# Four stacked attention layers: query products for four tiles on both row halves, and a transposed piece copied by ScalarE between two rectifier halves

## The chip, the cores and the metric

The kernel runs on one core of a Trainium2 chip, as one program in one launch. The metric is the device time of a whole execution in microseconds. The engines are named as in the profile: PE is TensorE's matmuls and PEld its weight loads, DVE is VectorE, ACT is ScalarE, POOL is GpSimd, SP is SyncE, which issues the transfers.

## The reference

Eight graphs of 2048 nodes with 64 features pass through four layers, each a dense 2048 x 2048 attention with an edge mask, a residual and a layer norm. The change lies in layer 2, which has four heads:

```
# --- layer 2 ---
v = einsum('bnd,hdo->bhno', x, Wv) + bv
q = einsum('bnd,hdo->bhno', x, Wq) + bq
k = einsum('bnd,hdo->bhno', x, Wk) + bk
scores = einsum('bhno,bhmo->bhnm', q, k) / sqrt(64)
scores = leaky_relu(scores, 0.2)
scores = scores + -1e10 * (1 - edge)
prop   = softmax(scores, axis=-1)
out    = mean over heads of (prop @ v)
x      = layernorm(x + leaky_relu(out, 0.2))
```

## The kernel before

Everything is float32. The graphs go in pairs, and there are four pairs. For each pair the program runs four stages in turn: layer 0 (`Rows(q, False)`), layer 1 (`Columns(q, False)`), layer 2 (`Rows(q, True)`, called the heads stage below) and layer 3 (`Columns(q, True)`). Only the heads stage is touched. It has 2 graphs x 4 heads x 16 row tiles = 128 tiles, each a tile of 128 rows by 2048 columns, so 512 tiles in the whole run. Every engine has a program of its own, written out by hand in order; semaphores tie them together, and no scheduler reorders anything.

In tile n the engines do this, each in this order:

- TensorE: operands of the next stage, where one is due (`side`); in every second tile of heads 0 to 2 one query product (L710), which makes 256 columns of the next head's query; the scores of tile n+2 (L698), in two halves of 1024 columns, each half two products with 64 rows of contraction that lie on the two row halves of the array (rows 0 to 63 and 64 to 127); the 16 transposes of tile n's probabilities (L722), in four pieces of four (called c0 to c3), each into one 512-column bank of PSUM; in every eighth tile a fold (L748); and half of the product of an earlier pair of tiles (L736).
- ScalarE: copy of a finished product (L838, in even tiles), copy of the query with its bias (L848), the leaky rectifier of tile n+2 (L809) in two halves, each behind its half of the scores; copy of piece c1 from PSUM to `turned` (L829); the exponential of tile n+1 (L818).
- VectorE: copies of pieces c0, c2 and c3 (L909); the mask and minimum of tile n+2 (L898) in two halves; in every eighth tile the mix of a fold (L923 to L931); and the layer norm of an earlier stage where it is due (`finish_vector`).

The pieces share a ring of `TURN = 3` banks with the query products, the folds and the side operands. The list `order` in `Rows.table` says in which order they take a bank, and a taker waits until the third one before it has been copied out. Where nothing else lies between, the fourth piece of a tile therefore takes the bank of the first:

```
for g, (key, reader) in enumerate(order):
    self.at[key] = T0 + (g % TURN) * BANK
    self.freed[key] = order[g - TURN][1] if g >= TURN else None
```

The banks of the scores are apart from the ring: the scores of a tile go to the four banks at `S0`, and each half waits for the rectifier of the tile before it.

Of the kernel before, what the change touches and what calls it, by code (L numbers as in the profile page):

```python
# [27 lines left out]
def build(nc, x, adj, w0, w0_t, a0, gamma, beta, w1, w1_t, b1, a1, ba1, a2, ba2,  # L28
# [10 lines left out]
    with ctx:  # L39
# [558 lines left out]

        class Rows:

            def __init__(self, q, heads):
                self.q, self.heads = q, heads
                self.k0 = q * PAIR + (4 if heads else 0)
                self.used_before = q * (12 * T) + (4 * T if heads else 0)
                self.stage = T * (HEADS if heads else 1)
                self.steps = 2 * self.stage
                self.n0 = q * (2 * T * (1 + HEADS)) + (2 * T if heads else 0)
                self.p0 = self.n0 // 2
                self.g0 = self.n0 // FOLD
                self.s0 = q * (2 * HEADS * T)  # L610
                self.u0 = q * (2 * (HEADS - 1) * 8)
                self.by_act = (1,) if heads else (1, 3)
                self.by_dve = (0, 2, 3) if heads else (0, 2)
                before = q * (2 * T * (2 + HEADS)) + (4 * T if heads else 0)
                self.act0 = before
                self.dve0 = 4 * self.n0 - before
                self.table()
# [8 lines left out]
            def evacuated(self, n, c):  # L626

                act = c in self.by_act
                mine = [k for k in range(4) if (k in self.by_act) == act]
# [3 lines left out]
            def query_count(self, p):  # L633

                s, pl = p * 2 // self.stage, p % (self.stage // 2)
                return self.u0 + s * ((HEADS - 1) * 8) + pl + 1

            def has_query(self, p):
                return self.heads and p % (self.stage // 2) < T * (HEADS - 1) // 2

            def table(self):
# [3 lines left out]
                for n in range(self.steps):  # L645
# [7 lines left out]
                    if n % 2 == 1 and self.has_query(n // 2):  # L653
                        order.append((("query", n // 2), (u_out, self.query_count(n // 2))))
                    for c in range(4):
# [23 lines left out]
        def rows_tensor(pe, r):  # L679
            heads, n0, p0 = r.heads, r.n0, r.p0  # L680

            def scores(n):
# [4 lines left out]
                if t % 2 == 0 and head > 0:  # L687
                    pe.wait_ge(u_out, r.query_count(s * (r.stage // 2) + (head - 1) * 8 + t // 2))
# [13 lines left out]
            def next_query(p):  # L702

                if not r.has_query(p):
                    return
                s, pl = p * 2 // r.stage, p % (r.stage // 2)
                head, q = pl // 8 + 1, pl % 8
                at = r.await_bank(pe, ("query", p))
                cols = slice(q * 2 * P, (q + 1) * 2 * P)
                pe.matmul(ps[:, at:at + 2 * P], mix_sb[0:D, head, :], feat_t[0:D, s, cols],  # L710
                          start=True, stop=True).then_inc(u_made, 1)

            def transposes(n):
# [4 lines left out]
                for c in range(4):  # L718
                    at = r.await_bank(pe, ("turn", n, c))
                    for u in range(4):  # L720
                        j = 4 * c + u
# [45 lines left out]
            def tile(n):  # L767
                r.side(side_tensor, pe, n, 0)
                if n % 2 == 1:
                    next_query(n // 2)  # L770
# [12 lines left out]
        def rows_scalar(act, r):  # L783
            heads, n0, p0 = r.heads, r.n0, r.p0

            def leaky(n):
# [4 lines left out]
                if not heads:  # L791
# [3 lines left out]
                    if n >= SLOTS:  # L795
                        act.wait_ge(r_turned, (n0 + n - SLOTS) * 4 + 4)
# [5 lines left out]
                if t == 0 and head == 0:  # L802
                    act.wait_ge(*out_by_unit[r.k0 + s, 4])
                for hf in range(2):
                    if n >= SLOTS:
                        act.wait_ge(r_turned, (n0 + n - SLOTS) * 4 + 2 + 2 * hf)
# [15 lines left out]
            def evacuate(n, c):  # L822

                at = r.at[("turn", n, c)]
                act.wait_ge(r_turned, (n0 + n) * 4 + c + 1)
# [3 lines left out]
                act.activation(turned[:, p % 2, 4 * c:4 * c + 4, (n % 2) * P:(n % 2 + 1) * P],  # L829
                               ps[:, at:at + BANK].rearrange("p (a b) -> p a b", a=4),  # L830
# [10 lines left out]
            def copy_query(p):  # L841
                if not r.has_query(p):
                    return
                pl = p % (r.stage // 2)
                head, q = pl // 8 + 1, pl % 8
                at = r.at[("query", p)]
                act.wait_ge(u_made, r.query_count(p))
                act.activation(query[:, head % 2, q * 2 * P:(q + 1) * 2 * P], ps[:, at:at + 2 * P],  # L848
                               ACT.Identity, bias=query_bias[:, head:head + 1]).then_inc(u_out, 1)
# [8 lines left out]
            def tile(n, lead_next):  # L858
# [3 lines left out]
                if n % 2 == 1:  # L862
                    copy_query(n // 2)
# [3 lines left out]
                leaky(n + 2)  # L867
                for c in r.by_act:
                    evacuate(n, c)
# [5 lines left out]
        def rows_vector(dve, r):  # L875
# [26 lines left out]
            def evacuate(n, c):  # L902

                at = r.at[("turn", n, c)]
                dve.wait_ge(r_turned, (n0 + n) * 4 + c + 1)
# [3 lines left out]
                dve.tensor_copy(turned[:, p % 2, 4 * c:4 * c + 4, (n % 2) * P:(n % 2 + 1) * P],  # L909
                                ps[:, at:at + BANK].rearrange("p (a b) -> p a b", a=4)).then_inc(r_evac_dve, 1)  # L910
# [35 lines left out]
            def tile(n):  # L946
                r.side(side_vector, dve, n, 0)
                for c in range(4):
                    if c not in r.by_act:
                        evacuate(n, c)  # L950
# [124 lines left out]
        def columns_scalar(act, r):  # L1075
# [17 lines left out]
            def recip(n):  # L1093
# [7 lines left out]
                else:  # L1101
                    act.wait_ge(r_turned, (r.rows_before - 2 + n) * 4)
# [231 lines left out]
```

## Time and profile before

| | |
|---|---|
| time, median of 3 runs (lowest to highest) | 5871.78 us (5869.8 to 5875.55) |
| the profiled execution's own time | 5874.21 us |
| its span, first to last instruction | 5872.4 us |
| PE busy | 5247.7 us, 89% |
| ACT busy | 4566.8 us, 78% |
| DVE busy | 4520.0 us, 77% |

Busy shares are means over all stages. A matmul in float32 appears in the trace as two records of PE, so a count of 384 means 192 instructions of the program. Times within the span are counted from its start. The first heads stage lies from about 425 to 1246 us, and the other three follow at 1883, 3337 and 4791 us.

### The profile page before, as it was taken

The page shows a single profiled execution, that of the slowest core. Times are in us where ns is not written, and L with a number is a line of the kernel's source. Part 1 is how long each engine was busy: PE and PEld are TensorE (multiplying, and loading weights), DVE is VectorE, ACT ScalarE, POOL GpSimd, SP SyncE. Part 2 cuts the span into 40 slices and gives each one's busy share as a digit, 9 for nine tenths or more (in the row PEclk, how much of TensorE's full clock was granted, in tenths as well). Part 3 has the DMA queues.
Part 4 walks back from the last instruction along what each step waited for, and adds up shares of the span by engine and source line. Part 5 has one row for each costly group of instructions (what it writes and reads, how often), then busy time and mean ns, then how long its engine had stood idle before and what let it go on. Part 6 is the DMA issues. An engine that isn't in the chain of part 4 may idle for free. (4 is left out here: it accounts for less than half of the span.)

```text
span 5872.4 us, 91036 instructions
## 1 busy us (share of the span) xinstructions
PE 5247.7 (89%) x36652; PEld 3136.3 (53%) x36652; DVE 4520.0 (77%) x7116; ACT 4566.8 (78%) x4831; POOL 24.1 (0%) x16
## 2 busy tenths in 40 slices
PE   6789999987778999998777899999887789999987
PEld 5446666543544666654354466665435446666542
DVE  6877777778877777777888777777788877777778
ACT  6777777778878777777887878777788787777777
POOL 0000000000000000000000000000000000000000
PEclk9999999999989999999998999999999899999999
DMA  4200000000410000000041000000005100000000
GB/s 156 87 1 1 1 1 1 1 1 22 155 69 1 1 1 1 1 1 1 22 166 57 1 1 1 1 1 1 1 22 180 44 1 1 1 1 1 1 1 8
DMA packets 55395, 149.23 MB, mean 25 GB/s; under 512 B 38208, under 2 KB 38592, under 8 KB 38592
## 3 DMA queue, kind: packets, MB, share of 16 engines
q1 hardware_dynamic: 54976, 143.41, 7.1%
q8 instruction: 292, 4.78, 0.3%
q14 instruction: 127, 1.04, 0.1%
HBM read 139.20 MB, written 4.19 MB: 24 GB/s over the span
## 5 line engine op out<-in xcount | busy, mean ns | idle before, releaser
L909 DVE COPY turned<-ps 128x512 f32<-128x512 f32 x1792 | 1186.5, 688 | 780.6 <-PE ps L722 778.0
L722 PE MATMUL ps<-ident,probs 128*128 128x128 f32 x10240 | 1373.3, 283 | 197.7 <-ACT probs L818 97.4
L722 PEld LDWEIGHTS ps<-ident,probs 128*128 128x128 f32 x10240 | 1116.4, 142 | 747.2 <-issue 400.1
L809 ACT ACTIVATE probs<-ps,head_bias 128x1024 f32<-128x1024 f32 x1024 | 1088.7, 1113 | 487.6 <-PE ps L698 487.5
L818 ACT ACTIVATE probs<-probs,lowest 128x2048 f32<-128x2048 f32 x640 | 1287.9, 2012 | 0.6 <-DVE lowest L888 0.6
L736 PE MATMUL ps<-turned,nodes 128*64 128x256 f32 x10240 | 1263.5, 390 | 2.2 <-ACT turned L829 2.2
L698 PE MATMUL ps<-feat_t,query 64*128 64x512 f32 x4096 | 1122.5, 616 | 4.0 <-DVE lowest L1182 2.6
L736 PEld LDWEIGHTS ps<-turned,nodes 128*64 128x64 f32 x10240 | 688.8, 138 | 391.7 <-issue 79.7
L898 DVE CUSTOM_DVE_ANT_0 probs<-probs,mask,lowest 128x1024 f32<-128x1024 f32 x512 | 657.7, 1284 | 76.0 <-DVE lowest L898 2.5
L698 PEld LDWEIGHTS ps<-feat_t,query 64*128 64x128 f32 x4096 | 435.8, 187 | 382.1 <-issue 358.3
L898 DVE CUSTOM_DVE_ANT_0 probs<-probs,mask 128x1024 f32<-128x1024 f32 x512 | 622.5, 1216 | 5.3 <-ACT probs L809 5.3
L1040 PE MATMUL ps<-turned,v_norm 128*64 128x512 f32 x2048 | 555.4, 668 | 65.7 <-DVE v_norm L1153 58.0
L1013 PE MATMUL ps<-ident_b,mask 128*128 128x128 fp8e5 x4096 | 330.7, 231 | 252.8 <-DVE turned L1166 191.9
L1114 ACT ACTIVATE turned<-turned,lowest 128x2048 f32<-128x2048 f32 x256 | 509.9, 1992 | 49.3 <-DVE lowest L1182 49.2
L829 ACT ACTIVATE turned<-ps 128x512 f32<-128x512 f32 x768 | 451.5, 599 | 101.3 <-PE ps L722 101.1
L1013 PEld LDWEIGHTS ps<-ident_b,mask 128*128 128x128 fp8e5 x4096 | 251.3, 103 | 485.0 <-DVE turned L1166 323.1
L1166 DVE SCALAR_TENSOR_TENSOR turned<-ps,less_beta,probs 128x1024 f32<-128x1024 f32 x256 | 316.8, 1279 | 105.0 <-PE ps L1024 98.0
L1182 DVE CUSTOM_DVE_ANT_0 turned<-ps,turned,lowest 128x1024 f32<-128x1024 f32 x256 | 328.7, 1284 | 38.2 <-DVE lowest L1182 1.5
L1182 DVE CUSTOM_DVE_ANT_0 turned<-ps,turned 128x1024 f32<-128x1024 f32 x256 | 311.5, 1217 | 7.5 <-PE ps L1013 6.5
L888 DVE CUSTOM_DVE_ANT_0 probs<-probs,mask 128x2048 f32<-128x2048 f32 x128 | 292.6, 2286 | 7.5 <-ACT probs L799 6.6
L1090 ACT ACTIVATE turned<-query,row_bias 128x2048 f32<-128x2048 f32 x128 | 255.2, 1994 | 52.9 <-PE ps L1040 42.5
L1040 PEld LDWEIGHTS ps<-turned,v_norm 128*64 128x64 f32 x2048 | 135.7, 148 | 279.0 <-issue 188.7
(131 smaller groups left out, 3913.9 us busy)
## 6 DMA issues: line engine op xcount, KB each, us to landing
adj_in<-in_adj SPq DMA_DIRECT2D x128, 1024.0 KB, 4.8
nodes<-in_x SPq DMA_DIRECT2D x8, 512.0 KB, 4.0
out<-tmp_a SPq DMA_DIRECT2D x8, 512.0 KB, 3.9
wv_sb<-in_wv SPq DMA_DIRECT2D x2, 64.0 KB, 2.1
probs<-in_wq_t SPq DMA_DIRECT2D x2, 64.0 KB, 2.3
probs<-in_wk_t SPq DMA_DIRECT2D x2, 64.0 KB, 2.5
probs<-in_bv SPq DMA_DIRECT2D x1, 128.0 KB, 3.1
w_sb<-in_w SPq DMA_DIRECT2D x2, 32.0 KB, 2.0
```

Of the source, the lines that this page charges most:

```text
L698: mm = pe.matmul(ps[:, S0 + col:S0 + col + BANK], query[rows, head % 2, t * P:(t + 1) * P], feat_t[rows, s, col:col + BANK], start=True, s ...
L722: mm = pe.transpose(ps[:, at + u * P:at + (u + 1) * P], probs[:, r.slot(n), j * P:(j + 1) * P], ident[:])
L736: mm = pe.matmul(ps[half:half + D, O0:O0 + 2 * P], nodes[:, s, j, :], turned[:, p % 2, j, :], start=(j < 2), stop=(j >= T - 2))
L809: act.activation(probs[:, r.slot(n), cols], ps[:, S0 + hf * HALF:S0 + (hf + 1) * HALF], ACT.Prelu, bias=head_bias[:, s, t, head:head + 1], ...
L818: act.activation(probs[:, r.slot(n), :], probs[:, r.slot(n), :], ACT.Exp, bias=lowest[:, n % SLOTS, 1:2], scale=-1.0, accum_out=denom[:, t ...
L829: act.activation(turned[:, p % 2, 4 * c:4 * c + 4, (n % 2) * P:(n % 2 + 1) * P], ps[:, at:at + BANK].rearrange("p (a b) -> p a b", a=4), A ...
L898: dve.tensor_tensor_reduce(row, row, mask[:, s, t, hf * HALF:(hf + 1) * HALF], GROW, first, ALU.add, ALU.min, lowest[:, n % SLOTS, hf:hf + ...
L909: dve.tensor_copy(turned[:, p % 2, 4 * c:4 * c + 4, (n % 2) * P:(n % 2 + 1) * P], ps[:, at:at + BANK].rearrange("p (a b) -> p a b", a=4)). ...
L1013: mm = pe.matmul(ps[:, at + u * P:at + (u + 1) * P], mask_f[:, s, hf * 8 + u, t * P:(t + 1) * P], ident_b[:], start=(u % 4 == 0), stop=(u ...
L1040: mm = pe.matmul(ps[up * D:(up + 1) * D, C0 + bank * BANK:C0 + (bank + 1) * BANK], v_norm[:, n % GROUP, :], probs_t[:, n % GROUP, q * BANK ...
L1114: act.activation(probs_t[:, n % GROUP, :], probs_t[:, n % GROUP, :], ACT.Exp, bias=lowest[:, n % 2, 1:2], scale=-1.0, accum_out=denom[:, n ...
L1182: dve.tensor_tensor_reduce(dst, ps[:, at:at + HALF], dst, GROW, first, ALU.add, ALU.min, lowest[:, n % 2, hf:hf + 1]).then_inc(c_used, 1)
```

## The change

Two edits, both in the heads stage alone.

1. Query products. A product of the query was issued in each odd tile of heads 0 to 2, on row half 0 alone. Now two are issued together in each tile with n % 4 = 1, the first on row half 0 and the second on row half 1 (`mix_sb` and `feat_t` hold the same data on both halves), into two banks of the ring. ScalarE copies both there, one behind the other. There are as many products and copies as before: 192.
2. The piece that ScalarE copies is c0 in place of c1, and it copies it between the two halves of the rectifier of tile n+2 instead of behind both. VectorE copies c1, c2 and c3 in place of c0, c2 and c3.

```
         class Rows:
...
-                self.by_act = (1,) if heads else (1, 3)
-                self.by_dve = (0, 2, 3) if heads else (0, 2)
+        BY_ACT = {False: (1, 3), True: (0,)}
+        BY_DVE = {False: (0, 2), True: (1, 2, 3)}
...
-                    if n % 2 == 1 and self.has_query(n // 2):
-                        order.append((("query", n // 2), (u_out, self.query_count(n // 2))))
+                    if self.quad_of(n) is not None:
+                        for up in range(2):
+                            order.append((("query", n // GROUP, up), (u_out, self.query_count(n // GROUP, up))))
...
+            def quad_of(self, n):
+
+                if not self.heads or n % GROUP != 1 or n % self.stage >= T * (HEADS - 1):
+                    return None
+                return n // GROUP
...
-                at = r.await_bank(pe, ("query", p))
-                cols = slice(q * 2 * P, (q + 1) * 2 * P)
-                pe.matmul(ps[:, at:at + 2 * P], mix_sb[0:D, head, :], feat_t[0:D, s, cols],
-                          start=True, stop=True).then_inc(u_made, 1)
+                ats = [r.await_bank(pe, ("query", m, up)) for up in range(2)]
+                for up in range(2):
+                    rows = slice(up * D, (up + 1) * D)
+                    cols = slice((t + 2 * up) * P, (t + 2 * up + 2) * P)
+                    pe.matmul(ps[:, ats[up]:ats[up] + 2 * P], mix_sb[rows, head + 1, :], feat_t[rows, s, cols],
+                              start=True, stop=True).then_inc(u_made, 1)
...
-                if n % 2 == 1:
-                    copy_query(n // 2)
+                copy_query(n)
...
-                leaky(n + 2)
-                for c in r.by_act:
-                    evacuate(n, c)
+                if heads:
+                    leaky(n + 2, (0,))
+                    for c in r.by_act:
+                        evacuate(n, c)
+                    leaky(n + 2, (1,))
+                else:
+                    leaky(n + 2)
+                    for c in r.by_act:
+                        evacuate(n, c)
```

The other lines of the diff write the counts of the semaphores in terms of these tables, with the same values outside the heads stage.

On TensorE, at the start of tile 41 of the first heads stage, one query product (L710) stood before the four score products (L698). Before:

```order
L710 MATMUL ps<-feat_t,mix_sb 128x256 [waits r_evac_act]
L698 MATMUL ps<-feat_t,query 128x512 [waits r_leaky]
L698 MATMUL ps<-feat_t,query 128x512
L698 MATMUL ps<-feat_t,query 128x512 [waits r_leaky]
L698 MATMUL ps<-feat_t,query 128x512
```

In the same tile of the changed kernel (the query product is now L730, the scores are L716):

```order
L730 MATMUL ps<-feat_t,mix_sb 128x256 [waits r_evac_dve]
L730 MATMUL ps<-feat_t,mix_sb 128x256
L716 MATMUL ps<-feat_t,query 128x512 [waits r_leaky]
L716 MATMUL ps<-feat_t,query 128x512
L716 MATMUL ps<-feat_t,query 128x512 [waits r_leaky]
L716 MATMUL ps<-feat_t,query 128x512
```

A second product has joined the first, and tile 43, which had one, has none.

Right behind these rows stand the transposes of the tile (L722), whose four pieces each wait for a bank, and the product (L736). Before:

```order
L722 MATMUL ps<-ident,probs 128x128 [waits r_evac_dve,r_probs]
L722 MATMUL ps<-ident,probs 128x128 x3
L722 MATMUL ps<-ident,probs 128x128 [waits r_evac_dve]
L722 MATMUL ps<-ident,probs 128x128 x3
L722 MATMUL ps<-ident,probs 128x128 [waits u_out]
L722 MATMUL ps<-ident,probs 128x128 x3
L722 MATMUL ps<-ident,probs 128x128 [waits r_evac_dve]
L722 MATMUL ps<-ident,probs 128x128 x3
L736 MATMUL ps<-turned,nodes 64x256 x8
```

Now (transposes L742, product L756):

```order
L742 MATMUL ps<-ident,probs 128x128 [waits r_evac_dve,r_probs]
L742 MATMUL ps<-ident,probs 128x128 x3
L742 MATMUL ps<-ident,probs 128x128 [waits u_out]
L742 MATMUL ps<-ident,probs 128x128 x3
L742 MATMUL ps<-ident,probs 128x128 [waits u_out]
L742 MATMUL ps<-ident,probs 128x128 x3
L742 MATMUL ps<-ident,probs 128x128 [waits r_evac_act]
L742 MATMUL ps<-ident,probs 128x128 x3
L756 MATMUL ps<-turned,nodes 64x256 x8
```

The last piece, c3, waits for ScalarE's copy of c0 where it waited for VectorE's, and in this tile two pieces instead of one wait for a query's copy.

On ScalarE, in the same tile, the query's copy (L848), both halves of the rectifier (L809), the copy of a piece (L829), the exponential (L818) and, in the next tile, the product's copy (L838) and the rectifier. Before:

```order
L848 ACTIVATE query<-ps,query_bias 128x256 [waits u_made]
L809 ACTIVATE probs<-ps,head_bias 128x1024 [waits r_scores,r_turned] x2
L829 ACTIVATE turned<-ps 128x4x128 [waits r_turned]
L818 ACTIVATE probs,denom<-probs,lowest 128x2048 [waits r_masked]
L838 ACTIVATE folded_in<-ps 128x256 [waits r_product]
L809 ACTIVATE probs<-ps,head_bias 128x1024 [waits r_scores,r_turned] x2
```

Now (L870, L828, L849, L837, L858):

```order
L870 ACTIVATE query<-ps,query_bias 128x256 [waits u_made] x2
L828 ACTIVATE probs<-ps,head_bias 128x1024 [waits r_scores,r_turned]
L849 ACTIVATE turned<-ps 128x4x128 [waits r_turned]
L828 ACTIVATE probs<-ps,head_bias 128x1024 [waits r_scores,r_turned]
L837 ACTIVATE probs,denom<-probs,lowest 128x2048 [waits r_masked]
L858 ACTIVATE folded_in<-ps 128x256 [waits r_product]
```

The piece's copy has moved between the two halves of the rectifier, and the second half now stands behind a wait for the transposes of the same tile.

## Rows read from the trace of the kernel before

**Rows 1.** The page, parts 1 and 2: busy time by engine; the granted clock.

```profile
PE 5247.7 (89%) x36652; PEld 3136.3 (53%) x36652; DVE 4520.0 (77%) x7116; ACT 4566.8 (78%) x4831; POOL 24.1 (0%) x16
...
PEclk9999999999989999999998999999999899999999
```

**Rows 2.** Busy time by window, first heads stage: PE, PEld, DVE, ACT, POOL; clock.

```profile
425.00:1246.00 821.00, 811.21 (x5560) 499.33 (x5560) 613.29 (x985) 635.00 (x754) 2.92 (x1) 0.99 0.00 1
```

**Rows 3.** PE's waits in the first heads stage: total us, times, longest.

```profile
PE ps L333 <- DVE adj_in L374: 3.8, 1, 3.8
PE ps L722 <- DVE turned L909: 3.7, 5, 1.1
```

**Rows 4.** The page, part 5, whole run: busy us, mean ns; idle before.

```profile
L722 PEld LDWEIGHTS ps<-ident,probs 128*128 128x128 f32 x10240 | 1116.4, 142 | 747.2 <-issue 400.1
L809 ACT ACTIVATE probs<-ps,head_bias 128x1024 f32<-128x1024 f32 x1024 | 1088.7, 1113 | 487.6 <-PE ps L698 487.5
```

**Rows 5.** Timeline of PE, tiles 44 to 46: start, duration, instructions.

```profile
718.16 1.99 PE L698 MATMUL ps<-feat_t,query 64*128 64x512 f32 x8
...
723.98 0.48 PE L710 MATMUL ps<-feat_t,mix_sb 64*128 64x256 f32 x1
...
730.23 1.99 PE L698 MATMUL ps<-feat_t,query 64*128 64x512 f32 x8
```

**Rows 6.** The query product's line over the whole run: ns min/median/max.

```profile
L710 PE MATMUL ps<-feat_t,mix_sb x384: 376/428/480, 438.8 to 5509.6; 64*128 64x256 f32 x192
```

**Rows 7.** Timeline of all engines in tile 43.

```profile
714.25 1.29 PEld L722 LDWEIGHTS ps<-ident,probs 128*128 128x128 f32 x12 [0.76 <-issue]
714.25 2.10 PE L722 MATMUL ps<-ident,probs 128*128 128x128 f32 x16
714.95 0.69 DVE L909 COPY turned<-ps 128x512 f32<-128x512 f32 x1 [1.82 <-PE ps L722]
...
715.69 0.42 PEld L722 LDWEIGHTS ps<-ident,probs 128*128 128x128 f32 x4
715.82 1.29 DVE L909 COPY turned<-ps 128x512 f32<-128x512 f32 x2 [0.18 <-PE ps L722]
```

**Rows 8.** Timeline of all engines in tile 68, with norm work on VectorE.

```profile
870.75 1.53 PE L722 MATMUL ps<-ident,probs 128*128 128x128 f32 x12
...
872.67 1.28 DVE L909 COPY turned<-ps 128x512 f32<-128x512 f32 x2
873.41 0.42 PEld L722 LDWEIGHTS ps<-ident,probs 128*128 128x128 f32 x4 [1.37 <-DVE turned L909]
```

**Rows 9.** The pieces' copies on ScalarE, whole run: ns min/median/max.

```profile
L829 ACT ACTIVATE turned<-ps x768: 570/597/677, 61.1 to 5622.3; 128x512 f32<-128x512 f32 x192
```

**Rows 10.** The pieces' copies on VectorE, whole run: ns min/median/max.

```profile
L909 DVE COPY turned<-ps x1792: 679/691/693, 61.5 to 5620.1; 128x512 f32<-128x512 f32 x200
```

**Rows 11.** Timeline of ScalarE's copy of a piece, and the load waiting for it.

```profile
438.09 0.61 ACT L829 ACTIVATE turned<-ps 128x512 f32<-128x512 f32 x1
...
438.75 0.18 PEld L710 LDWEIGHTS ps<-feat_t,mix_sb 64*128 64x128 f32 x1 [0.64 <-ACT turned L829]
```

**Rows 12.** Timeline of ScalarE, tiles 44 and 45.

```profile
718.27 0.38 ACT L838 ACTIVATE folded_in<-ps 128x256 f32<-128x256 f32 x1
719.39 2.13 ACT L809 ACTIVATE probs<-ps,head_bias 128x1024 f32<-128x1024 f32 x2 [0.74 <-PE ps L698]
721.40 0.60 ACT L829 ACTIVATE turned<-ps 128x512 f32<-128x512 f32 x1
721.88 2.02 ACT L818 ACTIVATE probs<-probs,lowest 128x2048 f32<-128x2048 f32 x1
...
724.72 0.47 ACT L848 ACTIVATE query<-ps,query_bias 128x256 f32<-128x256 f32 x1 [0.73 <-PE ps L710]
725.65 2.12 ACT L809 ACTIVATE probs<-ps,head_bias 128x1024 f32<-128x1024 f32 x2 [0.46 <-PE ps L698]
```

**Rows 13.** Timeline of VectorE, tile 44: the first piece's copy.

```profile
720.77 0.69 DVE L909 COPY turned<-ps 128x512 f32<-128x512 f32 x1 [1.08 <-PE ps L722]
```

More of the change, by code:

```diff
@@ L628, in evacuated, with turned, query_count @@
                 act = c in self.by_act
-                mine = [k for k in range(4) if (k in self.by_act) == act]
+                mine = self.by_act if act else self.by_dve
                 at = (self.act0 if act else self.dve0) + n * len(mine) + mine.index(c) + 1
                 return (r_evac_act if act else r_evac_dve), at
[L633 to L639, printed above, removed]
+            def turned(self, n, chunks):
+                return self.turned0 + n * len(self.chunks) + chunks
+            def query_count(self, m, up):
+                s, ml = m * GROUP // self.stage, m % (self.stage // GROUP)
+                return self.u0 + s * ((HEADS - 1) * 8) + 2 * ml + up + 1
+            def quad_of(self, n):
+                if not self.heads or n % GROUP != 1 or n % self.stage >= T * (HEADS - 1):
+                    return None
+                return n // GROUP
             def table(self):
@@ L768, in tile @@
                 r.side(side_tensor, pe, n, 0)
[L769 to L770 removed]
+                next_query(n)
                 scores(n + 2)
@@ L784, in rows_scalar, with leaky @@
             heads, n0, p0 = r.heads, r.n0, r.p0
-            def leaky(n):
+            def leaky(n, halves=(0, 1)):
                 if n >= r.steps:
@@ L801, in leaky @@
                     return
-                if t == 0 and head == 0:
+                if t == 0 and head == 0 and 0 in halves:
                     act.wait_ge(*out_by_unit[r.k0 + s, 4])
-                for hf in range(2):
+                for hf in halves:
                     if n >= SLOTS:
-                        act.wait_ge(r_turned, (n0 + n - SLOTS) * 4 + 2 + 2 * hf)
+                        act.wait_ge(r_turned, r.turned(n - SLOTS, len(r.chunks) if hf else r.half_chunks))
                     cols = slice(hf * HALF, (hf + 1) * HALF)
@@ L839, in copy_product, with copy_query @@
                                ACT.Copy).then_inc(r_prod_out, 1)
-            def copy_query(p):
-                if not r.has_query(p):
+            def copy_query(n):
+                m = r.quad_of(n)
+                if m is None:
                     return
[L844 to L849, printed above, removed]
+                s, head, t = r.place(m * GROUP)
+                for up in range(2):
+                    at = r.at["query", m, up]
+                    cols = slice((t + 2 * up) * P, (t + 2 * up + 2) * P)
+                    act.wait_ge(u_made, r.query_count(m, up))
+                    act.activation(query[:, (head + 1) % 2, cols], ps[:, at:at + 2 * P],
+                                   ACT.Identity, bias=query_bias[:, head + 1:head + 2]).then_inc(u_out, 1)
             def run(lead_next):
@@ L947, in tile @@
                 r.side(side_vector, dve, n, 0)
-                for c in range(4):
-                    if c not in r.by_act:
-                        evacuate(n, c)
+                for c in r.by_dve:
+                    evacuate(n, c)
                 if not heads and n + 3 < r.steps:
```

50 lines of the change are left out of this document (29 added, 21 removed).

## The prediction

> **What bounds the kernel now.** I read the busy time by engine first, then by window, then the waits, and last the timeline of single tiles. Over the run PE is busy 89% of the span, ScalarE 78% and VectorE 77% [rows 1], which decides nothing, since the stages have different limits. The change touches the heads stages alone. In the first of them PE is busy 811.21 of 821 us at a granted clock of 0.99, the higher level, with ScalarE at 635 and VectorE at 613 [rows 2]. What PE is seen to wait for there is small: 3.8 us once for an operand of the next stage, and 3.7 us in five places for VectorE's copies of transposed pieces [rows 3]. ScalarE, on the other hand, stands 487.5 us in the whole run before the rectifier, waiting for the scores [rows 4]. So PE sets the pace of these 512 tiles. What it stops doing comes off the time, as does any standstill that its busy time hides, and work on the other engines is free as long as it fits.
>
> One such standstill lies in every tile. The transposes' first twelve loads begin at 714.25 and take 1.29 us, the last four begin at 715.69 and take 0.42 [rows 7]. Eight loads are thus 0.87 us, 0.109 a step, and with 0.142 us for one load [rows 4] the thirteenth was due at 714.25 + 1.29 - 0.14 + 0.11 = 715.51. It came 0.18 us late, 0.05 us behind the end of VectorE's copy of the first piece (714.95 + 0.69 = 715.64) [rows 7], because the fourth piece takes the first one's bank. In matmuls, 16 took 2.10 us [rows 7], where twelve without a wait take 1.53 [rows 8] and four more 0.44, together 1.97: PE loses 0.13 us a tile. PE counts it as busy; it is seen only by counting steps.
>
> **The change, part by part.**
>
> *Query products.* From the scores of tile 44 (718.16) to the query of tile 45 (723.98) are 5.82 us, from there to the scores of tile 46 (730.23) 6.25 [rows 5]. A product on one row half thus costs PE 0.43 us, and there are 192 [rows 6]. What two on both halves cost, no row shows; the scores are nearest. Their four products have 2048 columns, which at 0.43 us for 256 would take 3.4 us one behind the other, and they take 1.99 from the first start to the last end [rows 5]. Two halves at once make 1.72, and 0.27 is the entry and the way out. So two products at once should cost what one does, 0.43; the upper bound is a quarter of 1.99, 0.50. I take 0.43: 96 pairs x (0.86 - 0.43) = 41 us saved, 35 by the other end.
>
> The Trainium skill ("TensorE: Matmul & The Clock Gate", section "Step-by-step: what each phase is for") says that only weight loads are pulled ahead, while matmuls stay in program order. Each product is two records here, so by that rule only the first one's second record and the second one's first would run together, three steps of 0.21 us where I count two. The trace does not bear this out for the scores: in that order eight records would need five steps of 0.43, 2.15 us, where 1.99 hold them all.
>
> Two query banks are now taken together, and the second waits for VectorE's copy of the third piece of the tile before. Copies of that kind end 717.11 - 714.25 = 2.9 us into the transposes [rows 7], some 7 us before the next query begins [rows 5], so this costs nothing. If VectorE were that late, the pair would wait for it.
>
> *The first piece by ScalarE.* ScalarE copies a piece in 0.597 us [rows 9], VectorE in 0.691 [rows 10], and behind ScalarE's copy too a waiting load starts 0.05 us later (438.09 + 0.61 = 438.70, then 438.75) [rows 11]. If ScalarE starts when VectorE does now, the fourth piece is released 0.094 us earlier, at 715.60 in the tile above, still 0.09 behind the 715.51 at which it was due. That no row shows with a load only a little late; the bounds are 0 and the whole 0.13. I take 0.094, the difference of the two copies: by 492 tiles (512 less the 20 below) 46 us.
>
> Does ScalarE start in time? In tile 44 the rectifier begins at 719.39, so its first half is over at 719.39 + 1.11 = 720.50 [rows 4, 12], and VectorE finds the first piece ready at 720.77 [rows 13]. ScalarE would stand 0.27 us there. It also loses an overlap: two halves back to back take 2.13 us where two alone take 2.23 [rows 4, 12]. So the second half and the exponential come 0.27 + 0.10 = 0.37 us later. Behind the second half wait VectorE's mask of that half and PE's scores of the next tile, behind the exponential the next tile's transposes. It ends now at 721.88 + 2.02 = 723.90 [rows 12]. A tile's transposes begin 1.9 us after its first product (in tile 44 from 718.16 to 720.77 - 0.70 = 720.07) [rows 5, 7, 13], so those of tile 45, which begins at 723.98, are not due before 725.9, and 0.37 fits. ScalarE itself has 0.74 us idle before the rectifier in the even tile [rows 12]; 0.37 and the 0.09 by which PE's tile shortens leave 0.28. In the tile with two query copies the second takes 0.47 us, into 0.46 idle, and the first has 0.73 before it [rows 12]. So ScalarE fits, with little over; without that cover the 0.37 us would cost up to 512 x 0.37 = 189 us.
>
> VectorE does three copies as before and begins with the second piece, 0.44 us later (four steps). Three copies from 715.39 end at 717.4 instead of 717.11 [rows 7, 10], which goes into 1.08 us idle before its next piece [rows 13]. Nobody needs those banks before the next tile's transposes, some 5 us on.
>
> *Late first pieces.* In the five places of the wait list VectorE is late with the first piece. In tile 68 it starts at 872.67 [rows 8], where 870.75 + 0.70 = 871.45 was due, and the load waits 1.37 us [rows 8]. ScalarE has none of VectorE's norm work. Of 4 x 3.7 = 15 us [rows 3] I take 11, since some tiles also hold norm steps of ScalarE; the bounds are 0 and 15.
>
> **Sum.** 41 + 46 + 11 = 98 us off the profiled execution's 5874.21 us gives 5776. The median of the runs is 2.4 us below that execution, so I forecast 5774 us.
>
> **The rivals.**
>
> 1. *The standstill goes entirely.* Weight loads might be issued early enough to cover the last 0.09 us. For it: now a load that is 0.18 late costs only 0.13. Against it: the 0.05 of slack that this shows does not cover 0.09. It gives 0.13 for 0.094: 492 x 0.036 = 18 us more, 5756.
>
> 2. *ScalarE comes late.* The 0.28 us left are the smallest margin. If its copy ends where VectorE's does now, the second term and the third go, and 5772 - 41 = 5831 is left. For it: the wait in mid-rectifier makes ScalarE follow PE twice a tile. Against it: its idle time, counted above in the tightest tiles.
>
> 3. *The pair overlaps in part.* If PE started the two products' four records strictly one behind the other, they would share one step of 0.21 us and not two, and a pair would cost 0.64: 96 x 0.21 = 20 us more, 5794. Against it speak the scores, whose 1.99 us leave no room for that [rows 5].
>
> 4. *Slower: ScalarE becomes the bound.* The second half of the rectifier is queued behind the transposes, these behind the exponential of the tile before, and that behind the rectifier. If this ring were longer than PE's tile of 5.8 us, each tile would grow. From the copy of the first piece it is 0.60 + 1.11 + 2.02, and 0.70 for the first transposes: 4.4 us and the short reading of a sum [rows 4, 7, 9, 12], so over a microsecond is to spare. ScalarE's round is the tighter: its copy would have to end 0.22 us later than I place it (0.09 to lose the gain, and 0.13 x 492 = 64 us to eat the other terms and 12 more), and before that the 0.28 and the 0.27 must be gone. So the round must be 0.77 us longer than the rows make it; then the time is 5772 + 12 = 5884, and 5 us more for each further 0.01.
>
> **Chances.** 0.2%, 12 us, is about what a measurement of this kernel tells from no change. The forecast 0.62, with 5762 to 5787 of its own; the first rival 0.17; the second 0.08; the third 0.06; slower 0.04; no change, by a mixture of the second and third, 0.03. The forecast, the first and the third rival hold 0.85 between 5748 (the first rival with 15 us of late pieces, and some for rounding) and 5808 (the third rival with half of the late pieces and part of the second). Faster has 0.93, same 0.03, slower 0.04.
>
> **What the profile would show.** Right: two query products with starts within 0.05 us on PE, in every fourth tile, which is 0.43 us longer than its neighbours; from the first transposes to the product about 0.09 us less in each tile; on ScalarE an idle of about 0.27 us before the first piece's copy, and 0.28 before the rectifier in even tiles; PE's waits for VectorE's copies gone from the heads stages. Wrong: the thirteenth load behind a copy of ScalarE that ends more than 1.30 us after the first load (the standstill is kept); no idle before the rectifier (ScalarE bounds); a pair tile 0.64 us longer (program order). The prediction falls as a whole if PE has gaps of its own between tiles.

## The result, and the profile after

| | before | changed |
|---|---|---|
| median (lowest to highest), 4 runs each | 5870.79 us (5865.95 to 5875.55) | 5776.18 us (5769.15 to 5777.51) |
| the profiled execution's own time; its span | 5874.21 us; 5872.4 us | 5775.87 us; 5774.1 us |

The ratio is 0.9836 (95%: 0.9819 to 0.9853), so the changed kernel is 1.6% faster. The forecast was 5774 us, in a range of 5748 to 5808.

The page of the changed kernel, part 1, answers to [rows 1]:

```profile
PE 5149.3 (89%) x36652; PEld 3097.8 (54%) x36652; DVE 4472.5 (77%) x7116; ACT 4581.5 (79%) x4831; POOL 24.1 (0%) x16
```

The busy time of PE fell by 98.4 us with the same number of records, as much as the profiled time (98.3). That is what a kernel bound by PE should show, when what goes is counted as busy.

Busy time by window of the changed kernel, for a stretch of the first heads stage (order of columns as in [rows 2]), and PE's waits in that stage (as in [rows 3]):

```profile
425.00:1221.00 796.00, 788.28 (x5560) 491.12 (x5557) 601.53 (x982) 637.01 (x754) 2.91 (x1) 0.99 0.00 1
```

```profile
PE ps L742 <- ACT probs L837: 1.7, 3, 0.9
PE ps L742 <- ACT turned L849: 1.2, 2, 0.9
...
PE ps L730 <- DVE turned L937: 0.4, 1, 0.4
```

PE is still busy almost all of the stretch. The five waits of the transposes for VectorE's copies (3.7 us) have gone; two for ScalarE's copies (1.2 us) and two more for its exponential stand in their place. One wait of 0.4 us for VectorE is left, at a pair of query products. As in [rows 3], the list ends before the last tile of the stage, which comes up under e9.

The timeline of all engines of the changed kernel, for a tile with a fold (its transposes, the fold, and the next tile's scores), tile 44 and the head of tile 45:

```profile
696.65 2.00 PE L742 MATMUL ps<-ident,probs 128*128 128x128 f32 x16
...
698.62 1.97 PE L768 MATMUL ps<-wv_sb,folded_in 128*128 128x64 f32 x16
...
702.39 1.99 PE L716 MATMUL ps<-feat_t,query 64*128 64x512 f32 x8
...
708.12 1.99 PE L716 MATMUL ps<-feat_t,query 64*128 64x512 f32 x8
...
708.48 0.38 ACT L858 ACTIVATE folded_in<-ps 128x256 f32<-128x256 f32 x1
...
709.36 1.11 ACT L828 ACTIVATE probs<-ps,head_bias 128x1024 f32<-128x1024 f32 x1 [0.50 <-PE ps L716]
...
710.04 1.76 PEld L742 LDWEIGHTS ps<-ident,probs 128*128 128x128 f32 x16 [0.76 <-issue]
...
710.73 0.60 ACT L849 ACTIVATE turned<-ps 128x512 f32<-128x512 f32 x1 [0.26 <-PE ps L742]
...
713.85 0.70 PE L730 MATMUL ps<-feat_t,mix_sb 64*128 64x256 f32 x4
...
714.38 1.88 PE L716 MATMUL ps<-feat_t,query 64*128 64x512 f32 x8
714.58 0.84 ACT L870 ACTIVATE query<-ps,query_bias 128x256 f32<-128x256 f32 x2 [0.27 <-PE ps L730]
```

Three things are to be seen. The two query products take 0.70 us from the first start to the last end, and the scores begin 0.53 us behind the first of them. The sixteen loads of the transposes now stand in one row of 1.76 us, where before they were twelve, a pause and four: 715.69 + 0.42 - 714.25 = 1.86 us [rows 7]. And ScalarE stands 0.26 us between the halves of the rectifier, until the first four transposes are done, then copies the first piece.

ScalarE's copy of a piece itself takes as long as ever: 600 ns on the mean over the whole run, 599 before. ScalarE's idle time before these copies rose from 101.3 us to 230.9.

The length of a stage is read from the first and the last start of the score products. For the second heads stage (line, ns min/median/max, then first and last start), before:

```profile
L698 PE MATMUL ps<-feat_t,query x1024: 589/589/1219, 1882.9 to 2699.2; 64*128 64x512 f32 x171
```

and changed:

```profile
L716 PE MATMUL ps<-feat_t,query x1024: 589/589/1219, 1854.4 to 2645.4; 64*128 64x512 f32 x171
```

816.3 us became 791.0. By the same row the first, third and fourth heads stages took 816.2, 816.1 and 816.2 us before and take 792.6, 790.5 and 792.6 now. The four together are 98.1 us shorter, so the whole gain lies within the heads stages.

### The profile page after: what moved, and what is told of

Same layout as the page of the kernel before. It is cut to its first block and busy times, and to the rows that moved or that the text cites. A ratio compares the mean times of both kernels' runs of the same rounds, so it can differ in the third digit from the quotient of the medians.

```text
span 5774.1 us, 91132 instructions
## 1 busy us (share of the span) xinstructions
PE 5149.3 (89%) x36652; PEld 3097.8 (54%) x36652; DVE 4472.5 (77%) x7116; ACT 4581.5 (79%) x4831; POOL 24.1 (0%) x16
## 5 line engine op out<-in xcount | busy, mean ns | idle before, releaser
L937 DVE COPY turned<-ps 128x512 f32<-128x512 f32 x1792 | 1138.8, 685 | 741.8 <-PE ps L742 739.5
L828 ACT ACTIVATE probs<-ps,head_bias 128x1024 f32<-128x1024 f32 x1024 | 1136.9, 1111 | 474.5 <-PE ps L716 464.7
L742 PE MATMUL ps<-ident,probs 128*128 128x128 f32 x10240 | 1324.2, 282 | 200.2 <-ACT probs L837 100.8
L742 PEld LDWEIGHTS ps<-ident,probs 128*128 128x128 f32 x10240 | 1114.8, 142 | 699.1 <-issue 397.1
L837 ACT ACTIVATE probs<-probs,lowest 128x2048 f32<-128x2048 f32 x640 | 1283.2, 2005 | 0.7 <-DVE lowest L915 0.6
L756 PE MATMUL ps<-turned,nodes 128*64 128x256 f32 x10240 | 1258.2, 389 | 2.2 <-ACT turned L849 2.2
L716 PE MATMUL ps<-feat_t,query 64*128 64x512 f32 x4096 | 1031.6, 615 | 4.0 <-DVE lowest L1209 2.6
L756 PEld LDWEIGHTS ps<-turned,nodes 128*64 128x64 f32 x10240 | 686.2, 138 | 388.4 <-issue 103.7
L849 ACT ACTIVATE turned<-ps 128x512 f32<-128x512 f32 x768 | 451.9, 600 | 230.9 <-PE ps L742 230.7
L716 PEld LDWEIGHTS ps<-feat_t,query 64*128 64x128 f32 x4096 | 373.3, 187 | 416.0 <-issue 395.3
```

The source lines that it names most:

```text
L716: mm = pe.matmul(ps[:, S0 + col:S0 + col + BANK], query[rows, head % 2, t * P:(t + 1) * P], feat_t[rows, s, col:col + BANK], start=True, s ...
L742: mm = pe.transpose(ps[:, at + u * P:at + (u + 1) * P], probs[:, r.slot(n), j * P:(j + 1) * P], ident[:])
L756: mm = pe.matmul(ps[half:half + D, O0:O0 + 2 * P], nodes[:, s, j, :], turned[:, p % 2, j, :], start=(j < 2), stop=(j >= T - 2))
L828: act.activation(probs[:, r.slot(n), cols], ps[:, S0 + hf * HALF:S0 + (hf + 1) * HALF], ACT.Prelu, bias=head_bias[:, s, t, head:head + 1], ...
L837: act.activation(probs[:, r.slot(n), :], probs[:, r.slot(n), :], ACT.Exp, bias=lowest[:, n % SLOTS, 1:2], scale=-1.0, accum_out=denom[:, t ...
L849: act.activation(turned[:, p % 2, j0:j0 + size, (n % 2) * P:(n % 2 + 1) * P], ps[:, at:at + size * P].rearrange("p (a b) -> p a b", a=size ...
```

## The experiments

Ten kernels were run, in three groups, each beside runs of the kernel before: e1 to e4 (median of before 5873.35 us), e5 to e8 (5872.48 us), and e9 and e10 (5875.34 us). The diffs are against the changed kernel unless it is said otherwise.

### e1 and e2: each edit alone

e1 keeps the pairs and puts ScalarE's copy of c1 back behind both halves:

```
-        BY_ACT = {False: (1, 3), True: (0,)}
-        BY_DVE = {False: (0, 2), True: (1, 2, 3)}
+        BY_ACT = {False: (1, 3), True: (1,)}
+        BY_DVE = {False: (0, 2), True: (0, 2, 3)}
...
-                if heads:
-                    leaky(n + 2, (0,))
-                    for c in r.by_act:
-                        evacuate(n, c)
-                    leaky(n + 2, (1,))
-                else:
-                    leaky(n + 2)
-                    for c in r.by_act:
-                        evacuate(n, c)
+                leaky(n + 2)
+                for c in r.by_act:
+                    evacuate(n, c)
```

> The pairs of query products alone; the pieces and ScalarE's order as before the change. Theory (PE sets the pace, and a pair costs it 0.43 us where two products cost 0.86): 96 x 0.43 = 41 us less than before, 5830 us, and the thirteenth load still 0.18 us late behind VectorE's copy. Rival (the order on ScalarE is what pays, the queries are hidden): no change, 5871 us.

Measured: 5839.33 us, ratio 0.9938 (0.9921 to 0.9956), 34 us below before with an interval of 26 to 46.

e2 takes the kernel before, with its single query products, and makes ScalarE copy c0 between the halves (the rectifier is split there as in the changed kernel):

```
-                self.by_act = (1,) if heads else (1, 3)
-                self.by_dve = (0, 2, 3) if heads else (0, 2)
+                self.by_act = (0,) if heads else (1, 3)
+                self.by_dve = (1, 2, 3) if heads else (0, 2)
...
```

> The first piece by ScalarE between the rectifier's halves alone; query products one by one as before. Theory (bank released 0.094 us earlier in 492 tiles, and the late first pieces gone): 46 + 11 = 57 us less than before, 5814 us. Rival (ScalarE comes late or the standstill has another cause): 5871 us or above. If the two parts are independent, the savings of this run and of the pairs alone add up to that of the whole change, 95 us.

Measured: 5824.63 us, 0.9919 (0.9904 to 0.9934), 49 us below before. The score products' row of the second heads stage, e1 and then e2:

```profile
L716 PE MATMUL ps<-feat_t,query x1024: 589/589/1220, 1868.4 to 2674.7; 64*128 64x512 f32 x171
```

```profile
L698 PE MATMUL ps<-feat_t,query x1024: 589/589/1220, 1873.0 to 2674.8; 64*128 64x512 f32 x171
```

The stage takes 806.3 and 801.8 us: 10.0 and 14.5 less than before. Over the four stages, read in the same way, e1 saves 38.5 us and e2 55.9, together 94.4 of the 98.1 that both edits save. The edits add up, so neither spends the other's gain. By the whole time the two sum to 83 of 95 us; the rest is within the intervals of the two.

The timelines of PE tell the same by the tile. e1, a pair tile and the one behind it:

```profile
715.06 0.70 PE L730 MATMUL ps<-feat_t,mix_sb 64*128 64x256 f32 x4
...
717.41 2.10 PE L742 MATMUL ps<-ident,probs 128*128 128x128 f32 x16
...
721.31 1.99 PE L716 MATMUL ps<-feat_t,query 64*128 64x512 f32 x8
723.23 2.10 PE L742 MATMUL ps<-ident,probs 128*128 128x128 f32 x16
```

From the product's end of a tile to the transposes there are 717.41 - 715.06 = 2.35 us with a pair and 723.23 - 721.31 = 1.92 without: a pair costs 0.43 us. The transposes still take 2.10, so e1 keeps the standstill.

### e3: both products of a pair on one row half

```
-                    rows = slice(up * D, (up + 1) * D)
+                    rows = slice(0, D)
```

> The changed kernel, but both query products of a pair on row half 0. Theory (what saves is that two halves work at once): a product costs 0.43 us again, so 41 us more than the changed kernel, 5817 us. Rival (what saves is that there are half as many places where queries stand between product and scores): as the changed kernel, 5776 us.

Measured: 5821.14 us, 0.9915 (0.99 to 0.993), 45 us above the changed kernel. PE's timeline of e3, around a pair:

```profile
716.09 2.00 PE L742 MATMUL ps<-ident,probs 128*128 128x128 f32 x16
...
722.67 2.00 PE L742 MATMUL ps<-ident,probs 128*128 128x128 f32 x16
...
728.40 2.00 PE L742 MATMUL ps<-ident,probs 128*128 128x128 f32 x16
```

The pair tile takes 722.67 - 716.09 = 6.58 us and the next 5.73, so the pair costs 0.85. It is the two halves, not the issuing of two products together, that saves: 96 x (0.85 - 0.43) = 40 us.

### e4 and e5: which piece, and where

e4 leaves the split, but ScalarE copies c1 there and VectorE c0. The fourth piece thus waits for VectorE again, while ScalarE still stands in mid-rectifier:

```
-        BY_ACT = {False: (1, 3), True: (0,)}
-        BY_DVE = {False: (0, 2), True: (1, 2, 3)}
+        BY_ACT = {False: (1, 3), True: (1,)}
+        BY_DVE = {False: (0, 2), True: (0, 2, 3)}
```

> The changed kernel, but ScalarE copies the second piece between the halves and VectorE the first, third and fourth. Theory (what counts is who frees the first piece's bank, because the fourth piece takes it): the standstill of 0.13 us and VectorE's late first pieces come back, 57 us more than the changed kernel, 5833 us. Rival (what counts is that ScalarE copies earlier, or that VectorE's three copies come in one go): as the changed kernel, 5776 us.

Measured: 5822.47 us, 0.9914 (0.9899 to 0.9929). It is slower than the changed kernel by 46 us, and faster than e1 by 17, which was not expected. PE's timeline of e4, a tile with a fold and the head of the next:

```profile
701.61 2.10 PE L742 MATMUL ps<-ident,probs 128*128 128x128 f32 x16
703.55 1.91 PE L768 MATMUL ps<-wv_sb,folded_in 128*128 128x64 f32 x16
...
707.26 1.99 PE L716 MATMUL ps<-feat_t,query 64*128 64x512 f32 x8
```

and of the kernel before:

```profile
706.06 2.10 PE L722 MATMUL ps<-ident,probs 128*128 128x128 f32 x16
708.13 1.97 PE L748 MATMUL ps<-wv_sb,folded_in 128*128 128x64 f32 x16
...
711.91 0.48 PE L710 MATMUL ps<-feat_t,mix_sb 64*128 64x256 f32 x1
```

The standstill is kept (2.10). But the fold starts 1.94 us behind the transposes instead of 2.07, and from the transposes to the next tile's first product there are 5.65 us instead of 5.85. The fold takes the next bank of the ring, that of c1, and so waits for the copy of c1. That is a second wait of the same kind, in 15 tiles of each stage; 60 x 0.20 = 12 us is most of the 17.

e5 leaves ScalarE the first piece, but copies it behind both halves:

```
-                if heads:
-                    leaky(n + 2, (0,))
-                    for c in r.by_act:
-                        evacuate(n, c)
-                    leaky(n + 2, (1,))
-                else:
-                    leaky(n + 2)
-                    for c in r.by_act:
-                        evacuate(n, c)
+                leaky(n + 2)
+                for c in r.by_act:
+                    evacuate(n, c)
```

> The changed kernel, but ScalarE copies the first piece behind both halves of the rectifier, as it copied the second one before. Theory (the fourth piece waits for this copy): the copy starts at the end of the second half, about 0.65 us later than now, and with the 0.035 us that are lost already each tile grows by some 0.6 us: 5776 + 512 x 0.6 = 6083 us. Rival (PE has other work or the wait is covered elsewhere): as the changed kernel.

Measured: 6081.54 us, 1.0347 (1.033 to 1.0364). The timeline of e5, one tile:

```profile
724.89 1.29 PEld L742 LDWEIGHTS ps<-ident,probs 128*128 128x128 f32 x12 [0.76 <-issue]
726.22 0.60 ACT L849 ACTIVATE turned<-ps 128x512 f32<-128x512 f32 x1
726.87 0.42 PEld L742 LDWEIGHTS ps<-ident,probs 128*128 128x128 f32 x4 [0.69 <-ACT turned L849]
```

The piece is ready at about 725.6 and is copied from 726.22; the thirteenth load, due at 724.89 + 1.29 - 0.14 + 0.11 = 726.15 by the prediction's count of steps, starts at 726.87. Who copies is worth little without the place.

### e6: a shorter first copy

ScalarE copies only half of the first piece, so the output lacks the other half of it; the copy ends 0.22 us earlier:

```
+                size = size // 2 if heads else size
```

> The changed kernel, but ScalarE copies only two of the four blocks of the first piece (the other two are left out of the product), so that the bank comes free 0.2 us earlier. Theory (the load, which is due one step ahead of its matmul, still comes 0.09 us late, and that costs 0.035 us a tile): the steps from the twelfth to the fourteenth matmul are 0.109 us each, and the time is 512 x 0.035 = 18 us less than that of the changed kernel, 5758 us. Rival (the 0.035 us are a cost of any wait there, met or not): no change, 5776 us.

Measured: 5765.57 us, 0.9816 (0.9802 to 0.9831), 11 us below the changed kernel. The timeline of e6:

```profile
709.57 1.73 PEld L742 LDWEIGHTS ps<-ident,probs 128*128 128x128 f32 x16 [0.76 <-issue]
...
710.26 0.38 ACT L850 ACTIVATE turned<-ps 128x256 f32<-128x256 f32 x1 [0.26 <-PE ps L742]
```

Without any wait the sixteen loads take 1.73 us. The changed kernel's 1.76 thus hold 0.03 us of standstill, and the 1.86 of before hold 0.13. In the 452 tiles without a fold this makes 14 us; the expected 18 counted the tiles with a fold too, which wait for c1 in any case. PE's timeline of e6 in such a tile:

```profile
696.21 1.97 PE L742 MATMUL ps<-ident,probs 128*128 128x128 f32 x16
...
698.18 1.97 PE L768 MATMUL ps<-wv_sb,folded_in 128*128 128x64 f32 x16
```

The fold begins 1.97 us behind the transposes, just as in the changed kernel, though the standstill among the transposes is gone.

### e7 and e8: ScalarE made later

One more instruction between the first half and the copy, which does nothing useful. In e7 it takes about as long as ScalarE stands there, in e8 longer:

```
+        scratch = sb("scratch", [P, 96])
...
                     leaky(n + 2, (0,))
+                    for _ in range(1):
+                        act.activation(scratch[:], ones[:, 0:96], ACT.Copy)
```

```
                     leaky(n + 2, (0,))
+                    act.activation(adj_in[:, 1, 0:640].bitcast(F32).rearrange("p (a b) -> p a b", a=5),
+                                   ones[:].unsqueeze(1).to_broadcast([P, 5, P]), ACT.Copy)
```

> The changed kernel with one more copy of 96 columns on ScalarE between the first half of the rectifier and the piece's copy, about 0.17 us of the 0.26 us that ScalarE stands there. Theory (that idle is real slack): no change, 5776 us, and the idle before the piece's copy shrinks to about 0.1 us. Rival (ScalarE's work is on the path): 512 x 0.17 = 87 us more.

Measured: 5777.4 us, 0.9836 (0.9821 to 0.985), the time of the changed kernel.

> The same with one copy of 640 columns, about 0.7 us. Theory (beyond the 0.26 us each further microsecond of ScalarE delays the fourth piece's load and so PE by as much): the piece's copy starts about 0.25 to 0.35 us late, 512 x 0.3 = 154 us more than the changed kernel, 5930 us. Rival (ScalarE's round already leaves no margin, so that all of it counts): 512 x 0.6 = 307 us more.

Measured: 5904.23 us, 1.0052 (1.0037 to 1.0067). ScalarE's timeline of e7, then that of ScalarE and the loads of e8:

```profile
711.23 0.27 ACT L892 ACTIVATE scratch<-ones 128x96 f32<-128x96 f32 x1
711.59 0.60 ACT L850 ACTIVATE turned<-ps 128x512 f32<-128x512 f32 x1
```

```profile
707.42 1.29 PEld L742 LDWEIGHTS ps<-ident,probs 128*128 128x128 f32 x12 [0.76 <-issue]
...
707.75 0.73 ACT L890 ACTIVATE adj_in<-ones 128x640 f32<-128x640 f32 x1
708.38 0.59 ACT L849 ACTIVATE turned<-ps 128x512 f32<-128x512 f32 x1
...
709.01 0.42 PEld L742 LDWEIGHTS ps<-ident,probs 128*128 128x128 f32 x4 [0.31 <-ACT turned L849]
```

In e7 the 0.27 us go into the idle of 0.26. In e8 the copy starts 708.38 - 707.42 = 0.96 us behind the first load, where the changed kernel has 0.69: 0.27 later. The 128 us that this costs are 0.25 us a tile on the mean. They fall on the tiles without a fold: from the transposes of one to those of the next there are 721.11 - 715.13 = 5.98 us, against 5.73 in the changed kernel. The tile shown has a fold, whose wait for c1 hides most of the delay: from its transposes to the next scores there are 713.21 - 707.42 = 5.79 us, against 5.74.

### e9 and e10: the last tile, and a better version

In the last tile of a stage of the changed kernel ScalarE copies the first piece only behind work for the next stage. The timeline there, and then a window that holds the end of it (columns as in [rows 2]):

```profile
1229.95 0.58 ACT L849 ACTIVATE turned<-ps 128x512 f32<-128x512 f32 x1
...
1230.58 1.11 PE L742 MATMUL ps<-ident,probs 128*128 128x128 f32 x4 [3.43 <-ACT turned L849]
...
1231.63 3.79 PE L1051 MATMUL ps<-feat_t 64*128 64x512 f32 x8
```

```profile
1229.00:1236.00 7.00, 5.42 (x19) 2.56 (x20) 2.51 (x3) 5.42 (x4) 0.00 (x0) 0.58 0.00 0
```

e9 puts the copy ahead of that work:

```
                     if n == r.steps - 1:
                         ...
+                        if heads:
+                            evacuate(n, 0)
                         lead_next(0)
+                        if heads:
+                            return r.side(side_scalar, act, n, 1)
```

> The changed kernel, but in the last tile of each heads stage ScalarE copies the first piece before the first reciprocal of the next stage (two activations of some 2 us) and not behind it. Theory (the wait of 3.7 us there is one of PE alone, since the next stage begins with ScalarE's reciprocals): the wait in the last tile shrinks to nothing, and the time moves by at most 4 x 1 us, 5772 to 5778 us. Rival (PE's wait there is on the path): 4 x 3.7 = 15 us less, 5761 us.

Measured: 5780.75 us, 0.9838 (0.9824 to 0.9851), no different from the changed kernel. PE's timeline of e9 at that place, and its window:

```profile
1229.45 2.00 PE L742 MATMUL ps<-ident,probs 128*128 128x128 f32 x16
1231.38 1.99 PE L1055 MATMUL ps<-feat_t 64*128 64x512 f32 x8
```

```profile
1229.00:1236.00 7.00, 4.37 (x30) 2.46 (x26) 3.19 (x5) 6.21 (x5) 0.00 (x0) 1.00 0.00 0
```

The wait is gone and so is the low clock at this place, but the time is not less. Counted from the last scores of the stage, e9 begins the first products of the next stage (L1055) 4.1 us earlier than the changed kernel, the second ones 1.9 us earlier, and the sixth ones, some 60 us on, at the same time. Part of the loss is the clock, which falls a little later instead. From 1236 to 1243 us it is 0.76 in e9 and 0.93 in the changed kernel, and the product in that window takes longer. In the changed kernel, then in e9:

```profile
1237.40 3.67 PE L756 MATMUL ps<-turned,nodes 128*64 128x256 f32 x32
```

```profile
1238.12 4.96 PE L756 MATMUL ps<-turned,nodes 128*64 128x256 f32 x32
```

At the other three stage ends e9 is as far ahead at first (3.7 to 4.2 us), and some 60 us on 0.2, 0.8 and 5.1 us are left of it. Where the rest of the lead goes, these runs do not settle.

e10 is e9, and the fourth piece goes into a bank of the scores, `S0`, which the first half of the rectifier has just left free. It then waits for no copy of a piece; the scores of tile n wait instead for the copy of the fourth piece of tile n - 3:

```
+                        if self.heads and c == 3 and n < self.steps - 2:
+                            self.at["turn", n, c] = S0
+                            self.freed["turn", n, c] = (r_leaky, (self.n0 + n + 2) * 2 + 1)
+                            continue
...
+                if n >= 3:
+                    pe.wait_ge(*r.evacuated(n - 3, 3))
```

> The kernel of the run before, and in all but the last two tiles of a heads stage the fourth piece takes a bank of the scores, which the first half of the rectifier has just read, and not the first piece's bank; the scores three tiles on wait for its copy. Theory (0.035 us a tile are left, and folds wait for the second piece's copy, some 0.14 us each, because they take its bank): steps of 0.109 us throughout, 512 x 0.035 + 64 x 0.14 = 27 us less than the changed kernel, 5749 us. Rival (the scores now wait for VectorE's last copy): no gain, or a loss of up to 512 x 0.1 = 51 us.

Measured: 5747.05 us (5742.04 to 5748.82), 0.978 (0.9767 to 0.9793). It is the fastest version, 29 us below the changed kernel. PE's timeline of e10, a tile with a fold and the head of the next:

```profile
693.18 1.97 PE L748 MATMUL ps<-ident,probs 128*128 128x128 f32 x16
...
698.69 1.99 PE L722 MATMUL ps<-feat_t,query 64*128 64x512 f32 x8
```

From the transposes to the next scores there are 698.69 - 693.18 = 5.51 us. In the changed kernel there are 702.39 - 696.65 = 5.74. That is 60 x 0.23 = 14 us in the tiles with a fold; 452 x 0.03 = 14 us of standstill in the others make 28 of the 29 measured. Against e9, on which e10 is built and beside which it ran, 34 us are measured; the two agree within their intervals. In e10 the ring holds three pieces and the fold, so the fold takes the bank of c0 and no longer that of c1, and both waits ease at once.

## Why the prediction was right, point by point

**The bound.** PE sets the pace of the heads stages, and a standstill counted as busy came off the time like any other work: shown by the busy time of PE, which fell by what the time did, and by e5 and e8, where a longer standstill lengthened each tile without a fold by as much.

**Query products, 41 us.** Right. A pair costs 0.43 us (e1) and 0.85 on one half (e3). Alone it gave 34 us with an interval of 26 to 46, by the score rows of the four stages 39, and undoing it cost 45. The third rival, 0.64 for a pair, has fallen. The rule cited from the Trainium skill ("TensorE: Matmul & The Clock Gate", section "Step-by-step: what each phase is for"), that matmuls stay in program order, would have had three steps of 0.21 us for a pair; the trace shows two, so for products on different row halves the measurement decides against that reading of it.

**The first piece by ScalarE, 46 us.** Right, and close to its size. The loads take 1.76 us instead of 1.86, 0.10 for the 0.094 forecast; over 492 tiles that is 49 us. The first rival, a standstill that goes entirely, has fallen: 0.03 us are left, and e6 and e10 show the 1.73 without it. The prediction put what is left at 0.036. What it did not see is the fold's wait for the copy of c1, which sets the tiles with a fold. There the gain is of another kind: the fold starts 698.62 - 696.65 = 1.97 us behind the transposes instead of 2.07, 0.10 as well, so the sum held. The fold's loads follow the end of c1's copy, whoever makes it. In the changed kernel:

```profile
697.78 0.69 DVE L937 COPY turned<-ps 128x512 f32<-128x512 f32 x1 [0.91 <-PE ps L742]
...
698.59 1.86 PEld L768 LDWEIGHTS ps<-wv_sb,folded_in 128*128 128x128 f32 x16 [0.18 <-issue]
```

The copy ends at 697.78 + 0.69 = 698.47 and the load starts 0.12 us later. Before, ScalarE's copy of c1 ended at 707.99 and the load started at 708.10:

```profile
708.10 1.86 PEld L748 LDWEIGHTS ps<-wv_sb,folded_in 128*128 128x128 f32 x16 [0.18 <-issue]
```

In e4 and e6 the distance is 0.12 too. Counted from the transposes, c1's copy ends at 1.82 us now and at 1.93 before, because VectorE now copies c1 first; that is the 0.10. e6, which removes the standstill and leaves c1's copy where it is, does not move the fold. That this gain has the size of the other, 0.10, is luck. Together with the late first pieces below the term makes 49 + 7 = 56 us, and e2, which has both without the pairs, saves 56 by the score rows of the four stages.

**ScalarE in time.** The idle before the first piece's copy was forecast as 0.27 and is 0.26, that before the query's copy is 0.27 (0.73 less the 0.37 and the 0.09). Before the rectifier of even tiles 0.28 was forecast and 0.50 is there. The step that failed is the sum of ScalarE's idle: the prediction counted one idle place in the even tile, and there was another before the product's copy. That copy began 0.11 us behind the scores' first start before (718.27 - 718.16 [rows 5, 12]) and begins 0.36 behind it now (708.48 - 708.12), so part of the delay went there and only 0.24 into the rectifier's 0.74. It cost nothing, since the margin is larger than forecast. The second rival has fallen with it.

**Late first pieces, 11 us.** Roughly right. In the wait list VectorE's 3.7 us have become 1.2 of ScalarE's, but the waits for the exponential rose, from one of 0.9 us to 1.7, so 3.7 - 1.2 - 0.8 = 1.7 us are gained in the stage, 7 us in four. In the last tile of the stage a wait of 0.61 us for VectorE has become one of 3.43 us for ScalarE, which the prediction missed altogether; e9, which takes it away, is no faster within its interval of 8 us either way. The terms as measured, 39 + 49 + 7 = 95 us, stand against 98 forecast and 98 found in the profiled execution. The terms are off by 2, 3 and 4 us, not all the same way, and runs of one kernel lie up to 10 us apart, so that the median of 5776 us came within 3 us of the forecast 5774 is in part luck.

**The slower rival.** ScalarE did not become the bound. Its price was nearly right all the same: it put 5884 us at a copy that ends 0.22 later and 5 us on each further 0.01. In e8 the copy ends 708.38 + 0.59 - 707.42 = 1.55 us behind the first load, against 710.73 + 0.60 - 710.04 = 1.29 in the changed kernel: 0.26 later, which makes 5904 by that rule, and 5904.23 was measured. So close a hit is luck in part, since the rule counts tiles with a fold like the others. In the second and the fourth rival the prediction writes 5772 us for the time before, which is 5872; 5831 and 5884 are the sums with 5872.

## What to carry to other kernels

Before counting on an engine's busy time, count the steps of equal instructions on it: a pause of 0.13 us inside a row of sixteen shows in no idle column, and 512 of them made 1% of this run. When buffers form a ring, list for every taker whose release it waits for, and shorten the release that is last, by the faster copier and above all by an early place in its queue; a buffer from elsewhere that is free at that moment does better still (e10). Products with half the rows are best issued in pairs on the two row halves.

## What the runs showed of the hardware

- Two float32 products of 256 columns on the two row halves cost 0.43 us together and 0.85 on one half; four records then lie within 0.70 us.
- A load that comes a little late costs less than its lateness: 0.18 us late cost 0.13 (the kernel before), 0.08 late cost 0.03 (in the changed kernel's tile 44 the thirteenth load starts at 711.38 and was due at 710.04 + 1.26), and 0.33 late cost 0.28 (e8: 709.01 + 0.42 - 707.42 = 2.01, against 1.73). About 0.05 us are free in all three.
- The granted clock fell after a short wait. PE waited 3.43 us up to 1230.58 and the window of 7 us around its end had a granted clock of 0.58; eight records of products took 3.79 us at the lower level (1.2 GHz), and 1.99 at the higher (2.4 GHz) in e9, which has no such wait there and a granted clock of 1.00.
